# A new front for the first mixer, and the first router's logits from x and y in channel form

## The edit

- The front of mixer 0 is reordered. ScalarE starts with its taps as each input matmul ends and no longer waits for A_log first; half 0 runs ahead of half 1 through convolution, projection and softplus; max(x) - w is formed before the logarithm arrives, so that one addition is left behind it. The copy of the turned du comes in two pieces, and the first decay goes ahead of the first products.
- z's normalization (VectorE) and tanh (ScalarE) are cut into four pieces each, put at scans 2 to 5 and behind states 6 to 9. The product with z, one GpSimd operation before, and ScalarE's pass that adds 1 become one fused VectorE operation in four pieces, at scans 9 to 12.
- Logits of ffn0: the gate weights are centred over the channels (a matmul with a matrix of -1/256), so the mean of a row drops out, and since 1/std is positive the top 4 can be picked from (x + y) @ centred gate. The part of x is made from x in channel form, loaded as a new input; the part of y from the gated y in channel form, before it is turned. The scale 1/std is put in ahead of the softmax.
- Half 0's gate, logits, top 4, addition to x, statistics and normalization are put between scans 18 and 30 of half 1. Behind the scans half 1's logits come ahead of its turn to token form; counts of each expert, slots and scatters of half 0 come ahead of half 1's normalization.
- The zeroing of the two DRAM buffers is cut into ten parts each, and with the loads of the first three experts it is issued between the loads of C rows instead of ahead of them. The weights of the softmax are finished among the first expert blocks. In ffn0's lead ScalarE, not VectorE, waits for all scatters.

```diff
+                load_up(e, q)
+                load_down(e, q)
             def c_row(t, q):
                 sp.dma_start(Csb[:, q, :], c0d[bass.ds(t, 1), :].to_broadcast([P, HALF])).then_inc(s_c0[q], 16)
-            for h in range(2):
-                sp.wait_ge(s_c0d[h], 16)
+            def next_row(i, q):
+                sp.wait_ge(hc_done, i * CR + q - CR + RING + 1)
+                c_row(i * CR + q, q)
+            sp.wait_ge(s_c0d[0], 16)
             for t in range(CR):
                 c_row(t, t)
-            with sp.Fori(1, STEPS // CR) as i:
-                for q in range(CR):
-                    sp.wait_ge(hc_done, i * CR + q - CR + RING + 1)
-                    c_row(i * CR + q, q)
+            sp.wait_ge(s_c0d[1], 16)
+            sp.wait_ge(dve_s.sem, DVE["zero"])
+            ZR = (NB + 1 + RING) // ZPARTS
+            for t in range(CR, CR + ZPARTS):
+                next_row(t // CR, t % CR)
+                zero_rows(xd, (t - CR) * ZR, ZR)
+            for q in range(WR):
+                for t, load in ((CR + ZPARTS + 2 * q, load_up), (CR + ZPARTS + 2 * q + 1, load_down)):
+                    next_row(t // CR, t % CR)
+                    load(q, q)
+            for t in range(CR + ZPARTS + 2 * WR, STEPS):
+                next_row(t // CR, t % CR)
+                n = (t - CR - ZPARTS - 2 * WR) * ZR
+                if n < NB:
+                    zero_rows(yd, n, min(ZR, NB - n))
...
@@ -362,9 +385,17 @@
             def prep0():
                 pe.wait_ge(s_in[0], 32)
-                mark(project_in(0, 0), "xin0_0")
-                pe.wait_ge(s_ctx, 16)
-                mark(project_in(0, 1), "xin0_1")
+                for h in range(2):
+                    if h:
+                        pe.wait_ge(s_ctx, 16)
+                    for d in range(ND):
+                        mark(pe.matmul(ps[:, 2 * d + h, :], inp[:, 0, d * P:(d + 1) * P],
+                                       ctx_sb[:, h * HALF:(h + 1) * HALF], start=True, stop=True), f"xin0_{h}_{d}")
+                pe.wait_ge(s_gate0, 16)
+                pe.wait_ge(pool_s.sem, POOL["zero"])
+                for c in range(KC):
+                    ins = pe.matmul(ps[:, 7, 0:E0], ones[:, :], gate0[:, c, :], start=(c == 0), stop=(c == KC - 1))
+                mark(ins, "gsum0")
...
                         ins = pe.matmul(ps[:, 4 + h, :], xpr[:, 0, d, :], u[:, d, h * HALF:(h + 1) * HALF],
                                         start=(d == 0), stop=(d == ND - 1))
                     mark(ins, f"xdbl0_{h}")
-                for h in range(2):
                     pe.wait_ge(act_s.sem, AC[f"bc0_{h}"])
                     for d in range(ND):
-                        ins = pe.matmul(ps[:, 2 * d + h, :], dtp_w[:, 0, d * P:(d + 1) * P],
+                        ins = pe.matmul(ps[:, 2 * h + d, :], dtp_w[:, 0, d * P:(d + 1) * P],
                                         dtlo[0:DR, h * HALF:(h + 1) * HALF], start=True, stop=True)
                     mark(ins, f"dtp0_{h}")
+                    if h == 0:
+                        pe.wait_ge(s_in[2], 16)
+                    turn_BT(h)
             def xdbl1(h):
...
                     if j == 2:
+                        pe.wait_ge(dve_s.sem, DVE["lx0"])
                         turn_du(1)
                     if j == 4:
                         pe.wait_ge(dve_s.sem, DVE["duT0_1"])
                         y_init(1)
                 pair(NS // RING, 0)
-                with pe.Fori(NS // RING + 1, STEPS // RING) as j:
+                for j in range(NS // RING + 1, STEPS // RING):
                     pair(j, 1)
+                    if j == 10:
+                        logits0(0)
+                    if j == 12:
+                        pe.wait_ge(dve_s.sem, DVE["lg0_0"])
+                        turn_y(0, 0)
                 ysum(1, 0, STEPS - 2)
-                turn_y(0, 0)
                 ysum(1, 1, STEPS - 1)
+            def x_logits0():
+                pe.wait_ge(s_xT, 16)
+                pe.wait_ge(dve_s.sem, DVE["max0_1"])
+                pe.wait_ge(act_s.sem, AC["abs0_1"])
+                for j in range(TT):
+                    for c in range(KC):
+                        ins = pe.matmul(ps[:, 3, j * E0:(j + 1) * E0], xT[:, c, j * P:(j + 1) * P], gate_c[:, c, :],
+                                        start=(c == 0), stop=(c == KC - 1))
+                mark(ins, "lx0")
+            def logits0(h):
+                pe.wait_ge(dve_s.sem, DVE[f"yz0_{h}"])
+                for j in range(TT // 2):
+                    t = (h * TT // 2 + j) * P
+                    for d in range(ND):
+                        ins = pe.matmul(ps[:, 4 * h, j * E0:(j + 1) * E0], t0[:, d, t:t + P], gate_c[:, d, :],
+                                        start=(d == 0), stop=(d == ND - 1))
+                mark(ins, f"logit0_{h}")
...
             def earlier0():
-                pe.wait_ge(dve_s.sem, DVE["sel0"])
                 mk = maskb[:, :, :].rearrange("p j e -> p (j e)")
                 for j in range(TT):
-                    rank_of(E0, j, ps[:, 5, j * E0:(j + 1) * E0])
-                for i in range(TT):
-                    ins = pe.matmul(ps[:, 5, TT * E0:(TT + 1) * E0], tri[:, 1, :], mk[:, i * E0:(i + 1) * E0],
-                                    start=(i == 0), stop=(i == TT - 1))
+                    if j == TT // 2:
+                        pe.wait_ge(dve_s.sem, DVE["sel0_1"])
+                        for i in range(TT):
+                            ins = pe.matmul(ps[:, 4, TT * E0:(TT + 1) * E0], tri[:, 1, :], mk[:, i * E0:(i + 1) * E0],
+                                            start=(i == 0), stop=(i == TT - 1))
+                        mark(ins, "count0")
+                    ins = rank_of(E0, j, ps[:, 5, j * E0:(j + 1) * E0])
                 mark(ins, "pos0")
...
+                        mark(act.activation(u[:, d, t], ps[:, 2 * d + h, :], ACT.Identity, scale=hpar[:, 0, d, 3:4],
+                                            bias=hpar[:, 0, d, 4:5]), f"tap0_{h}_{d}")
+                def tanh_u0(h):
                     act.wait_ge(dve_s.sem, DVE[f"conv0_{h}"])
-                    mark(act.activation(t0[:, :, t], u[:, :, t], ACT.Tanh), f"th_u0_{h}")
-                for h, t in enumerate(halves):
+                    mark(act.activation(t0[:, :, halves[h]], u[:, :, halves[h]], ACT.Tanh), f"th_u0_{h}")
+                def take_xdbl0(h):
                     act.wait_ge(pe_s.sem, PE[f"xdbl0_{h}"])
-                    mark(act.activation(dtlo[:, t], ps[0:64, 4 + h, :], ACT.Copy), f"bc0_{h}")
-                for h, t in enumerate(halves):
+                    mark(act.activation(dtlo[:, halves[h]], ps[0:64, 4 + h, :], ACT.Copy), f"bc0_{h}")
...
                     act.wait_ge(pe_s.sem, PE[f"dtp0_{h}"])
                     for d in range(ND):
-                        ins = act.activation(t1[:, d, t], ps[:, 2 * d + h, :], ACT.Abs, bias=par[:, 0, d, 5:6])
+                        ins = act.activation(t1[:, d, t], ps[:, 2 * h + d, :], ACT.Abs, bias=par[:, 0, d, 5:6])
                     mark(ins, f"abs0_{h}")
                     act.wait_ge(act_s.sem, AC[f"abs0_{h}"])
                     mark(act.activation(t0[:, :, t], t1[:, :, t], ACT.Exp, scale=-1.0), f"e0_{h}")
+                tanh_u0(0)
+                act.wait_ge(s_in[1], 48)
+                mark(act.activation(negA[:, :, :, :], alog[:, :, :, :], ACT.Exp), "negA")
+                take_xdbl0(0)
+                tanh_u0(1)
+                exp0(0)
+                take_xdbl0(1)
+                exp0(1)
                 for h in range(2):
                     act.wait_ge(pe_s.sem, PE[f"BT0_{h}"])
...
             def mixer0():
-                act.wait_ge(dve_s.sem, DVE["duT0_0"])
-                for n in range(CR):
+                decay0(0, 0, 0)
+                products0(0, 0, 0)
+                for n in range(1, NS):
                     step0(0, n, n % RING)
-                    gate0_parts(n - 1)
-                with act.Fori(CR // RING, NS // RING) as j:
-                    for q in range(RING):
-                        step0(0, j * RING + q, q)
+                    if 6 <= n < 6 + B:
+                        tanh_z0(n - 6)
                 act.wait_ge(pool_s.sem, POOL["delta0_1"])
                 act.wait_ge(dve_s.sem, DVE["duT0_1"])
...
                 pool.wait_ge(act_s.sem, AC[f"bc0_{h}"])
                 pool.dma_start(c0d[h * NS:(h + 1) * NS, :], dtlo[48:64, h * HALF:(h + 1) * HALF]).then_inc(s_c0d[h], 16)
             t = slice(HALF, TOK)
-            pool.wait_ge(dve_s.sem, DVE["du0_0"])
+            pool.wait_ge(dve_s.sem, DVE["w0_1"])
+            pool.tensor_tensor(delta[:, :, t], delta[:, :, t], du[:, :, t], ALU.subtract).then_inc(pool_s.sem, 1)
+            pool.wait_ge(pool_s.sem, POOL["mw0_1"])
             pool.wait_ge(act_s.sem, AC["ln0_1"])
-            pool.tensor_tensor(t1[:, :, t], t1[:, :, t], du[:, :, t], ALU.subtract).then_inc(pool_s.sem, 1)
```

(211 more changed lines are left out.)

158 lines of the change are left out of this document (66 added, 92 removed), and 4 rows, old and new, of the table DVE.

## The program it belongs to

```python
x = x + mixer0(ctx_1024, layernorm(x))       # 1024 tokens, 256 channels, 16 states
x = x + ffn0(layernorm(x))                   # 16 experts, top 4
x = x + mixer1(ctx_1024, layernorm(x))
x = x + ffn1(layernorm(x))                   # 64 experts, top 6, and a shared one

def mixer(hidden, z):
    u = silu(conv4(in_proj(hidden)) + conv_b)
    dt_low, B, C = split(x_proj(u))
    dt = softplus(dt_proj(dt_low) + dt_proj_b)
    A = -exp(A_log)
    state = state * exp(dt * A) + dt * u * B ; y = sum over 16 states of state * C
    return (y + D * u) * silu(z)

def ffn0(x):
    logits = x @ gate_inp.T
    topv, topi = top_k(logits, 4);  w = softmax(topv)
    return sum over the 4 chosen experts of w * (silu(x @ W_gate.T) * (x @ W_up.T)) @ W_down.T
```

## Where the time went without the edit

| what | us |
|---|---|
| median of 3 runs (lowest, highest) | 687.81 (687.05, 688.96) |
| the profiled execution's own time | 688.5 |
| its span in the profile | 686.7 |
| first input matmul of mixer 0 starts | 4.57 |
| first and last scan of mixer 0 start | 51.57, 146.60 |
| router logits of mixer 0's output, both halves, done (copy to SBUF starts) | 169.76 |
| first and eighth scatter start | 178.90, 188.86 |
| first expert matmul (turning its rows) | 193.41 |
| busy over the span: PE, DVE, ACT, POOL | 576.4, 449.5, 338.3, 420.2 |

### Its profile

One profiled execution on the slowest core, in us unless ns is written; L12 is line 12 of the kernel. 1 busy time (PEld: TensorE's weight loads), 2 busy tenths in 40 slices (PEclk: granted clock), 3 DMA queues, 4 the chain that ended last, 5 costly groups with the idle time before them and its releaser, 6 DMA issues.

```text
span 686.7 us, 9963 instructions
## 1 busy us (share of the span) xinstructions
PE 576.4 (84%) x2540; PEld 390.7 (57%) x2541; DVE 449.5 (65%) x579; ACT 338.3 (49%) x639; POOL 420.2 (61%) x254
## 2 busy tenths in 40 slices
PE   3555999995469999999999999996057998999996
PEld 1233555545134556666666666664055886888885
DVE  2665778875961478888888888226677758454443
ACT  2369999951124655555555555333022343444442
POOL 0144888861477018888888889671541756665673
PEclk9556999996669999999999999999558999999998
DMA  8981223383133466687666684453201222223210
GB/s 277 350 244 42 71 89 104 95 279 112 46 122 135 132 226 219 218 279 237 224 229 217 224 294 146 122 150 130 84 6 41 70 70 69 93 80 113 76 63 31
DMA packets 58182, 99.70 MB, mean 145 GB/s; under 512 B 6928, under 2 KB 34656, under 8 KB 58152
## 3 DMA queue, kind: packets, MB, share of 16 engines
q1 hardware_dynamic: 30984, 59.91, 26.9%
q10 hardware_dynamic: 23904, 30.81, 13.8%
q0 software_dynamic: 3264, 8.61, 3.8%
HBM read 74.97 MB, written 24.33 MB: 145 GB/s over the span
## 4 chain that ended last, share of the span: by engine, by line
PE 66%; DVE 14%; ACT 6%; issue 5%; POOL 4%; DMA 2%; ACTq 1%; SPq 1%; POOLq 0%; DVEq 0%
PE ps L523 20%; PE ps L557 12%; PE ps L621 11%; PE ps L431 7%; PE ps L424 4%; PE ps L548 3%; PE ps L538 2%; DVE pg L1601 1%; PE ps L496 1%; DVE hx L1604 1%; DVE hT L1611 1%; DVE u L1195 1%; POOL xd L1111 1%; POOL delta L1141 1%; POOL hC L1073 1%
## 5 line engine op out<-in xcount | busy, mean ns | idle before, releaser
L1073 POOL TENSOR_TENSOR hC<-hs,Csb 128x1024 f32<-128x1024 f32 x64 | 152.2, 2379 | 73.9 <-DVE hs L1291 67.4
L1291 DVE TENSOR_TENSOR_SCAN hs<-dA,ps 128x1024 f32<-128x1024 f32 x64 | 146.2, 2286 | 29.6 <-PE ps L424 14.6
L523 PE MATMUL ps<-ug,xdT 128*128 x376 | 160.0, 548 | 3.3 <-ACT xdT L890 1.3
L523 PEld LDWEIGHTS ps<-ug,xdT 128*128 128x128 f32 x376 | 67.2, 192 | 47.1 <-issue 45.5
L557 PE MATMUL ps<-dn,hT 112*128 x376 | 89.4, 380 | 3.1 <-ACT xdT L890 2.1
L1485 DVE SCALAR_TENSOR_TENSOR pg<-th,ps 128x448 f32<-128x448 f32 x47 | 29.1, 620 | 86.4 <-ACT th L882 86.1
L809 ACT ACTIVATE dA<-delta,negA 128x510 f32<-128x510 f32 x128 | 84.4, 709 | 0.6 <-DVE hs L1291 0.6
L1165 POOL TENSOR_TENSOR h_lo<-hT,h_hi 128x512 fp32r<-128x512 f32 x32 | 41.8, 1306 | 66.8 <-ACT h_hi L1032 66.8
L1130 POOL TENSOR_TENSOR y<-y,hC 128x1024 f32<-128x1024 f32 x32 | 75.4, 2356 | 2.5
L557 PEld LDWEIGHTS ps<-dn,hT 112*128 112x128 f32 x376 | 67.6, 190 | 11.7 <-issue 4.2
L431 PE MATMUL ps<-hC,ident 128*128 128x512 f32 x128 | 62.1, 608 | 1.3 <-POOL hC L1073 1.3
(11 more groups left out here) (206 smaller groups left out, 1004.9 us busy)
## 6 DMA issues: line engine op xcount, KB each, us to landing
ug<-in_up0T SPq DMA_DIRECT2D x16, 896.0 KB, 5.2
g1w<-in_grp SPq DMA_DIRECT2D x32, 384.0 KB, 3.0
Bsb<-bcd ACTq DMA_DIRECT2D x35, 256.0 KB, 4.0
Csb<-bcd ACTq DMA_DIRECT2D x34, 256.0 KB, 3.8
Csb<-c0d SPq DMA_DIRECT2D x32, 256.0 KB, 3.2
dn<-in_down0T SPq DMA_DIRECT2D x16, 448.0 KB, 6.3
xd<-ysb SPq DMA_DIRECT2D x1, 6400.0 KB, 21.5
xd_sb<-xd ACTq DMA_DIRECT2D x50, 128.0 KB
```

The lines of the kernel that those rows point to most:

```text
L523: ins = pe.matmul(ps[:, 2 + part, 0:H0], xdT[:, c % 2, kc, :], ug_flat[:, bass.ds(w * (KC * 2 * H0) + (kc * 2 + part) * H0, H0)], start=(k ...
L1073: return pool.tensor_tensor(hC[:, q, :, :], hs[:, q, :, :], Csb[:, c, :].unsqueeze(1).to_broadcast([P, ND, HALF]), ALU.mult)
L1291: return dve.tensor_tensor_scan(hs[:, q, :, :].rearrange("p a b -> p (a b)"), dA[:, q, :, :].rearrange("p a b -> p (a b)"), driven.rearran ...
```

## Measured

New time over old: 0.9946, so faster.

The changed kernel takes 685.4 us (median of 14 runs, 683.29 to 689.13) against 689.9 us of the kernel before in the same comparison (685.98 to 694.53): a ratio of 0.9946, with a 95% interval of 0.9924 to 0.9968. It is faster by about half a per cent. A gain of 28 us, some 4%, had been forecast. The span of the profiled execution went from 686.7 to 682.3 us.

A forecast was written before the change was run, and what follows sets the result against it. Until the first expert block one serial chain was taken to bound the kernel: front, scans at ScalarE's pace, routing. The terms -12 - 1 - 15 = -28 gave 660 us, range 649 to 670.

The forecast's parts named there:

- the front: Start to first scan: taps start near 6 and a 1.2 us subtraction leaves the chain; first scan about 12 us earlier, near 40.
- the 31 steps between first and last scan: Scans: z's stall goes, about -7; tanh in pieces gives back about 2, VectorE's pieces about 4; net -1.
- the routing: Behind the last scan: first scatter about 16 us earlier relative to it, of which about 15 stays at the first expert.
- the price of VectorE's pieces: Among the scans: some 16 us of pieces, in part absorbed by the double buffers, give back about 4 us.
- 0.5 us of slack a step: VectorE's assumed spare time in each scan step, set against some 16 us of added pieces.
- the steady stretch: Scans at ScalarE's pace, about 2.8 us a step: ScalarE busy 60.40 of 61 us, VectorE 10 and GpSimd 9 to spare.
- ScalarE's tanh in pieces: Among the scans: tanh cut into pieces on the saturated ScalarE gives back about 2 us.
- The -7 us for z's stall: Scans: 31 steps took 95.0 us against 87 at 2.8; some 8 went to z's gate, and that stall goes.
- Behind the first expert: Rest of the kernel after the routing: everything there should only shift.
- The forecast of a slower kernel: Scans: VectorE's pieces and 26 extra DMAs make steps 3.8 us instead of 2.8; about 692 us; chance of slower 0.04.
- the two-deep ring: Scan steps' ring, which VectorE's pieces and 26 extra DMAs among C rows might break, giving back 32 us over 32 steps.

## Review

### Why the prediction was wrong

The forecast was 660 us, 28 less, from three stages: -12 in the front (to the first scan), -1 in the 31 steps between first and last scan, -15 in the routing (from the last scan to the first expert rows). Measured were -5.9, +13.3 and -12.3 us (the last is 46.81 to 34.47 us). That the kernel became faster at all, as forecast, is the small balance of large errors: the span lost only 4.4 us.

**The main cause: VectorE and GpSimd shut each other out.** The change puts VectorE operations with two SBUF inputs, or in the fast one-input form from SBUF to SBUF, beside GpSimd operations on SBUF, and whichever comes second waits for the other to end. A pair of z's normalizations takes 0.71 us beside an idle GpSimd and 2.77 beside its multiply of 2.46; a comparison of 64 elements takes 0.23 and 2.28. This was removed in three places: GpSimd waits in the front, and two normalizations are written as a two-input form that reads its scale from PSUM. The kernel then took 668.59 us, a ratio of 0.9704 (0.9669 to 0.974) to the kernel before, where the change alone has 0.9946 (0.9924 to 0.9968). The difference is about 17 us. Some 10.5 us of it can be laid at these three places by the traces; 3 more are small matmuls that ran at a higher granted clock in that execution, for which no edit is shown to be the cause, and the rest is open. The exclusion is what the Trainium skill states in "SBUF — State Buffer", section "Who interferes with whom": VectorE shares a port pair with GpSimd as an exclusive lock, taken in its two-port modes and, against a GpSimd operation that reads SBUF, by two SBUF inputs. The trace agrees: scans, additions with one PSUM operand and the row statistics kept their times (2.29, 1.20 and 1.38 us) in the same places.

**The step that failed was the price of VectorE's pieces.** The prediction took some 16 us of pieces at their own durations, counted 0.5 us of slack a step, and gave back 4 us in all. Measured were some 14: 5 for z's pieces and 9 for half 0's routing. It had read that GpSimd has 9 of 61 us to spare in the steady stretch, but did not ask what happens in the other 52. Before the change VectorE did only scans and one copy among these steps, all with an input from PSUM, so the rows of before could not show the exclusion there. Measured: z's pieces cost some 5 us by exclusion, which held three of the four. Scans 2 to 6 took 19.44 us, and 13.65 with these pieces in the PSUM form and the turn of half 1's du moved behind them; scans 2 to 16 together became 5.2 us shorter. Half 0's routing costs 9.05 us on scans 16 to 31 (50.16 us, and 41.11 with it placed behind the scans), of which 5 us are exclusion at three operations (2.05, 1.0 and 2.0 us above their times beside an idle GpSimd). The other 4 were not traced; VectorE's own work in these scans grew by 12 us (46.27 busy against 34.30), 7 of them without exclusion. ScalarE's tanh in pieces, priced at 2 us, cannot be seen: scans 6 to 16 took 28.51 us, and 28.24 before.

**The -7 us for z's stall did not come, because other stalls took its place.** The old one was real: the first six steps took 25.14 us before, against 17 at the steady pace. But the 32 small matmuls of the x part, 6.85 us on TensorE at half clock (0.50 granted), stood ahead of the third step's turn and were in no term of the sum. With them moved into TensorE's idle time before the scans, scans 0 to 2 took 5.05 us instead of 10.20, and the kernel 682.94 us, whose interval overlaps with that of the change alone. With both these matmuls and the exclusion out of the way the first six steps took 20.05 us, so 5.1 of the 7 us are there. The move gave the kernel nothing on top of the removed exclusion (671.49 against 668.59 us). In the execution with only the exclusion removed the same matmuls took 3.85 us, at 0.93 granted, so there was less to win; what raised the clock is open.

**The front: right in its mechanism, half its size.** The taps started at 6.84 us, where about 6 had been forecast. The first scan came at 45.63 instead of near 40. 3.64 us of that is exclusion again: GpSimd no longer waited for half 0's du, so its work on half 1 ran over VectorE's delta and du. With the wait back, the way from the delta add to the first scan took 8.25 us instead of 11.89, and the kernel 681.13 us. A wait that looked idle had kept two engines apart. About 2 us more by which the front is short of its forecast were not traced.

**The routing: right, 3 us short.** The first scatter came 13.0 us closer to the last scan, of 16 forecast. TensorE had been idle for 3.43 us before the last accumulation and did it at about half clock (0.54 granted), in 3.63 us instead of 1.98 at full clock. Most of this shortening is the same work moved: with half 0's routing put back behind the scans that stretch took 30.55 us instead of 19.30, the scans were 9.05 us shorter, and the kernel took 686.06 us, the same within its interval. In that order the way to the first scatter was only 1.75 us shorter than before the change (30.55 against 32.30), so the logits from x and y in channel form are not shown to bring much by themselves.

**Behind the first expert the kernel only shifted**, as forecast (493.3 and 493.9 us). **The forecast of a slower kernel**, 3.8 us a step, blamed VectorE's pieces and the 26 DMAs put among the loads of C rows. The pieces did slow the steps, to 3.34 us in scans 16 to 31 where 2.78 was the pace before, but more than half of that by exclusion and not by the two-deep ring; the DMAs did not: with DMA engines 0.90 busy and half 0's routing out of the way the scans ran at 2.74 us a step.

### What to carry to other kernels

Before VectorE work is placed beside GpSimd work, look at its operands, not only at its duration: in the form with two SBUF inputs, or the fast one-input form, it took its own time plus what was left of GpSimd's operation here, and even one on 128x4 elements paid. Moving one small operand to PSUM gave some 5 us back here, in a form that is slower by itself. Before a wait is dropped as needless, ask which two engines it kept apart; and price small matmuls by the clock that TensorE is granted where they will stand (32 of them took 6.85 us at 0.50 granted and 3.85 at 0.93).

### What the runs showed that was not expected

- The exclusion goes both ways: where z's product on VectorE (0.67 us, two SBUF inputs) started 0.16 to 0.17 us ahead of GpSimd's multiply, that took 2.73 us instead of 2.37.
- An operation on 128x4 elements took 1.18 us: it started at 142.49, beside GpSimd's multiply of 141.27 to 143.64, and ended with it. With GpSimd idle it took 0.17 us in the kernel before.
- The three edits together gave 17 us, though the operations they free account for some 10.5. Of the rest, 3.1 us are the small matmuls in scans 0 to 2 at a higher granted clock; the cause of that was not tried apart.
